# Causal attention: four heads on two halves of the array, maxima split in columns on GpSimd and sent in one transfer per half, queue order of the loads changed

### Which function is being tuned?

```python
q = _gelu(jnp.concatenate([q_c, q_r], axis=-1)).reshape(b, s, H, HD).transpose(0, 2, 1, 3)
k = _gelu(jnp.concatenate([k_c, k_r], axis=-1)).reshape(b, s, H, HD).transpose(0, 2, 1, 3)
scale = 1.0 / math.sqrt(HD)
scores = jnp.einsum('bhqd,bhkd->bhqk', q, k) * scale
causal = jnp.triu(jnp.ones((s, s), dtype=bool), k=1)
scores = jnp.where(causal[None, None], -jnp.inf, scores)
attn = jax.nn.softmax(scores, axis=-1)
out = jnp.einsum('bhqk,bhkd->bhqd', attn, v)
```

### What does the change do?

The 128 rows of query and key tiles become two groups of 64: two heads of a round in the upper rows, two in the lower, each with 48 rows of parts and its own three rows for the maxima. `score` and `shifted_score` use one group each, and `units` is reordered so that a score follows a shifted score of the other group. The mask of the first pass becomes two matmuls of 64 rows per diagonal block; that of the second is dropped, and GpSimd zeroes the exponentials above the diagonal (`clear`) before `weigh` reads them. GpSimd cuts the maxima while they still lie in columns; TensorE turns all pieces in one bf16 matmul, ScalarE copies them out as bf16, and one transfer per row group writes three rows. Query and key loads have semaphores of their own, are twice as many and half as large, and stand elsewhere in SyncE's queue: the second half's queries ahead of the maxima, its keys behind them. Setting up the masks is cut below.

```diff
 NG0 = H0 // G0
 TERMS = 6
 KQK = TERMS * HD0
-FULL = P - 3
+RG = 2
+ROWS = P // RG
+FULL = ROWS - 3
 
 
...
 
 def units(c):
 
-    return [(h, qt, k0, min((qt + 1) * P - k0, CH)) for h in range(G0)
-            for qt in range(c * TPC, (c + 1) * TPC) for k0 in range(0, (qt + 1) * P, CH)]
+    NP = G0 // RG
+    of = [[(r * NP + p, qt, k0, min((qt + 1) * P - k0, CH)) for k0 in range(0, (c + 1) * CH, CH)
+           for qt in range(c * TPC, (c + 1) * TPC) for p in range(NP)] for r in range(RG)]
+
+
+    return [u for n in range(0, len(of[0]), NP) for r in reversed(range(RG)) for u in of[r][n:n + NP]]
 
...
         sb = lambda name, shape, dt=FP: ctx.enter_context(nc.sbuf_tensor("at_" + name, shape, dt))
         sem = lambda name: take_semaphore(nc, g, "at_" + name)
         ps = g["ps"]
-        q_rows = [sb(f"q{i}", [P, 2, G0, CH], BF) for i in range(2)]
-        k_rows = [sb(f"k{i}", [P, G0, S], BF) for i in range(2)]
+        NP = G0 // RG
+        q_rows = [sb(f"q{i}", [P, 2, NP, CH], BF) for i in range(2)]
+        k_rows = [sb(f"k{i}", [P, NP, S], BF) for i in range(2)]
         values = [sb(f"v{i}", [P, TPB, G0, 32]) for i in range(2)]
-        above = sb("above", [P, P], BF)
-        below = sb("below", [P, P], BF)
-        mask32 = [sb(f"mask32{i}", [P, P]) for i in range(2)]
+        pick = sb("pick", [P, 2, P], BF)
+        above = sb("above", [P, 2, P], BF)
         part_max = [sb(f"pm{i}", [P, 2, G0 * TPC, 2]) for i in range(2)]
         neg_max = [sb(f"nm{i}", [P, G0 * TPC]) for i in range(2)]
-        max_row = [sb(f"mr{i}", [G0 * TPC, P]) for i in range(2)]
-        max_part = [sb(f"mp{i}", [G0 * TPC, 3, P], BF) for i in range(2)]
+        NG = NP * TPC
+        rest = [sb(f"re{i}", [P, 2, RG * NG]) for i in range(2)]
+        pieces = [sb(f"pc{i}", [P, RG, 3, NG], BF) for i in range(2)]
+        max_part = [sb(f"mp{i}", [RG * 3 * NG, P], BF) for i in range(2)]
...
         pv_of = lambda c, kt: c * TPC + kt
         SCORES = 3
-        SENT = 3 * 16
-        LOADED = (len(QRUNS) + len(KRUNS)) * 16
-
-        rows_loaded = [[sem(f"rl{i}{k}") for k in range(2)] for i in range(2)]
-        ones_set, masks_set, v_set, v_ready = sem("on"), sem("ms"), sem("vs"), sem("vr")
+        SENT = RG * 16
+        LOADED_Q, LOADED_K = RG * len(QRUNS) * 16, RG * len(KRUNS) * 16
+        row_half = lambda h: slice(h // NP * ROWS, (h // NP + 1) * ROWS)
+        row_group = lambda h: slice(h // NP * ROWS, h // NP * ROWS + FULL)
+
+        q_loaded = [[sem(f"lq{i}{k}") for k in range(2)] for i in range(2)]
+        k_loaded = [[sem(f"lk{i}{k}") for k in range(2)] for i in range(2)]
+        ones_set, masks_zero, masks_set, v_set, v_ready = sem("on"), sem("mz"), sem("ms"), sem("vs"), sem("vr")
...
-        nm_step, max_kept = sem("nq"), sem("mk")
+        nm_step, max_kept, cleared = sem("nq"), sem("mk"), sem("cl")
...
+        diagonal = lambda c, kt: c * TPC <= kt < (c + 1) * TPC
+        NDIAG = 2 * TPC
...
-                def load(it, side, part):
+                def load_q(it, side, part):
                     b, grp = it // NG0, it % NG0
-                    for op, runs in enumerate((QRUNS, KRUNS)):
-                        src = parts[op].rearrange("h t d k -> (t d) h k")
-                        row = 0
-                        for first, n in runs:
-                            rows = slice(row, row + n * HD0)
-                            dst = k_rows[side][rows, :, part * CH:(part + 1) * CH] if op else q_rows[side][rows, part, :, :]
-                            sp.dma_start(dst, src[first * HD0:(first + n) * HD0, bass.ds(grp * G0, G0),
-                                                  bass.ds(b * S + part * CH, CH)]).then_inc(rows_loaded[side][part], 16)
+                    src = parts[0].rearrange("h t d k -> (t d) h k")
+                    for r in range(RG):
+                        row = r * ROWS
+                        for first, n in QRUNS:
+                            sp.dma_start(q_rows[side][row:row + n * HD0, part, :, :],
+                                         src[first * HD0:(first + n) * HD0, bass.ds(grp * G0 + r * NP, NP),
+                                             bass.ds(b * S + part * CH, CH)]).then_inc(q_loaded[side][part], 16)
                             row += n * HD0
 
+                def load_k(it, side, part):
+                    b, grp = it // NG0, it % NG0
+                    src = parts[1].rearrange("h t d k -> (t d) h k")
+                    for r in range(RG):
+                        row = r * ROWS
+                        for first, n in KRUNS:
+                            sp.dma_start(k_rows[side][row:row + n * HD0, :, part * CH:(part + 1) * CH],
+                                         src[first * HD0:(first + n) * HD0, bass.ds(grp * G0 + r * NP, NP),
+                                             bass.ds(b * S + part * CH, CH)]).then_inc(k_loaded[side][part], 16)
+                            row += n * HD0
+
                 def send_max(it, side, c):
 
-                    sp.wait_ge(nmT_step, 10 * it + 5 * c + 5)
-                    for k in range(3):
-                        row = q_rows[side][FULL + k:FULL + k + 1, c, :, :]
-                        sp.dma_start(row.rearrange("o h (t q) -> o (h t) q", q=P), max_part[c][:, k, :]).then_inc(max_sent, 16)
+                    sp.wait_ge(max_kept, 2 * it + c + 1)
+                    for r in range(RG):
+                        rows = q_rows[side][r * ROWS + FULL:(r + 1) * ROWS, c, :, :]
+                        sp.dma_start(rows.rearrange("k h (t q) -> k (h t) q", q=P),
+                                     max_part[c][r * 3 * NG:(r + 1) * 3 * NG, :]).then_inc(max_sent, 16)
 
                 sp.wait_ge(ones_set, 4)
                 for it in range(2):
                     for part in range(2):
-                        load(it, it, part)
+                        load_q(it, it, part)
+                        load_k(it, it, part)
                 send_max(0, 0, 0)
 
                 def body(it, side, follow):
+                    if follow and later(it):
+
+                        sp.wait_ge(pv_done, NPV * it)
+                        load_q(it + 1, 1 - side, 1)
                     send_max(it, side, 1)
+                    if follow and later(it):
+                        load_k(it + 1, 1 - side, 1)
                     if follow:
                         send_max(it + 1, 1 - side, 0)
                     if follow > 1:
 
                         sp.wait_ge(pv_done, NPV * it + pv_of(1, TPC))
-                        load(it + 2, side, 0)
-                        sp.wait_ge(pv_done, NPV * (it + 1))
-                        load(it + 2, side, 1)
+                        load_q(it + 2, side, 0)
+                        load_k(it + 2, side, 0)
 
                 iterations(sp, body)
...
                 def cut(it, c):
 
-                    left, m = max_row[c][:, :], max_part[c]
-                    pool.wait_ge(max_kept, 2 * it + c + 1)
+                    n, m = neg_max[c][:, :], pieces[c]
+                    left = [rest[c][:, k, :].rearrange("p (r g) -> p r g", r=RG) for k in range(2)]
+                    pool.wait_ge(nm_ready, 2 * it + c + 1)
                     pool.sem_inc(pool_past, 1)
-
-                    ops = (lambda: nc.gpsimd.tensor_copy(m[:, 0, :], left),
-                           lambda: nc.gpsimd.tensor_tensor(left, left, m[:, 0, :], ALU.subtract),
-                           lambda: nc.gpsimd.tensor_copy(m[:, 1, :], left),
-                           lambda: nc.gpsimd.tensor_tensor(left, left, m[:, 1, :], ALU.subtract),
-                           lambda: nc.gpsimd.tensor_copy(m[:, 2, :], left))
-                    for n, op in enumerate(ops):
+                    if later(it):
+                        pool.wait_ge(nmT_ready, 2 * it + c - 1)
+                        pool.sem_inc(pool_past, 1)
+
+                    n = n.rearrange("p (r g) -> p r g", r=RG)
+                    ops = (lambda: nc.gpsimd.tensor_copy(m[:, :, 0, :], n),
+                           lambda: nc.gpsimd.tensor_tensor(left[0], n, m[:, :, 0, :], ALU.subtract),
+                           lambda: nc.gpsimd.tensor_copy(m[:, :, 1, :], left[0]),
+                           lambda: nc.gpsimd.tensor_tensor(left[1], left[0], m[:, :, 1, :], ALU.subtract),
+                           lambda: nc.gpsimd.tensor_copy(m[:, :, 2, :], left[1]))
+                    for k, op in enumerate(ops):
                         op().then_inc(nmT_step, 1)
-                        pool.wait_ge(nmT_step, 10 * it + 5 * c + 1 + n)
+                        pool.wait_ge(nmT_step, 10 * it + 5 * c + 1 + k)
                         pool.sem_inc(pool_past, 1)
+
+                def clear(it, c, kt):
+
+                    pool.wait_ge(p_ready, it * NU + BASE[c] + (kt + 1) * G0 + RING)
+                    pool.sem_inc(pool_past, 1)
+                    lo = kt * P - c * CH
+                    block = probs[pv_of(c, kt) % 3][:, :, lo:lo + P]
```

(99 more changed lines are left out.)

### Where does the old version spend its time?

One profiled execution on the slowest core, in us unless ns is written; L12 is line 12 of the kernel. 1 busy time (PEld: TensorE's weight loads), 2 busy tenths in 40 slices (PEclk: granted clock), 3 DMA queues, 4 the chain that ended last, 5 costly groups with the idle time before them and its releaser, 6 DMA issues. The chain is left out here.

```text
span 2723.1 us, 45585 instructions
## 1 busy us (share of the span) xinstructions
PE 2322.0 (85%) x14170; PEld 1163.8 (43%) x14170; DVE 1906.2 (70%) x2979; ACT 1343.7 (49%) x2916; POOL 1006.3 (37%) x911
## 2 busy tenths in 40 slices
PE   7399999998699999985877777768999797999887
PEld 3144444443444344331232323224666543666643
DVE  6787777773444444477998888967888535888833
ACT  4266666666422222237555454545666423666632
POOL 4411111112400000036666666656666324666511
PEclk9699999999599999987999999988999898999989
DMA  4300000000000000000000000010111000111101
GB/s 156 91 16 28 24 26 28 24 25 1 12 0 0 0 0 0 0 1 0 0 0 1 0 0 0 0 66 20 29 31 31 21 0 12 30 29 29 29 5 31
DMA packets 45034, 54.23 MB, mean 20 GB/s; under 512 B 8400, under 2 KB 36048, under 8 KB 44496
## 3 DMA queue, kind: packets, MB, share of 16 engines
q1 hardware_dynamic: 44880, 52.26, 7.0%
HBM read 25.63 MB, written 9.44 MB: 13 GB/s over the span
## 5 line engine op out<-in xcount | busy, mean ns | idle before, releaser
L832 DVE TENSOR_REDUCE at_pm<-ps 128x1 f32<-128x512 f32 (+3 forms) x768 | 383.9, 551 | 106.0 <-PE ps L662 67.4
L798 ACT ACTIVATE at_p<-ps 128x512 f32<-128x512 f32 (+3 forms) x768 | 336.3, 489 | 178.9 <-PE ps L684 126.4
L1679 POOL TENSOR_TENSOR sc_seen<-hT 128x1024 f32<-128x1024 f32 x128 | 301.0, 2352 | 185.9 <-DVE hT L1735 156.9
L1735 DVE TENSOR_TENSOR_SCAN hT<-sc_decay,ps 128x1024 f32<-128x1024 f32 x128 | 292.6, 2286 | 18.9 <-ACT sc_decay L1643 12.3
L1580 PE MATMUL ps<-sc_seen,ident 128*128 128x512 f32 x512 | 263.5, 639 | 37.1 <-POOL sc_seen L1679 27.5
L662 PE MATMUL ps<-at_k,at_q 125*128 125x512 bf16 (+3 forms) x768 | 251.4, 330 | 42.4 <-DMA at_k<-qk_parts 33.9
L681 PE MATMUL ps<-at_q,at_k 128*128 128x512 bf16 (+3 forms) x768 | 247.1, 327 | 3.0 <-ACT at_p L798 2.4
L1279 ACT ACTIVATE mi_gate<-ps,w_odd 128x512 f32<-128x512 f32 (+1 forms) x136 | 93.6, 688 | 312.5 <-PE ps L1228 296.2
L1648 ACT ACTIVATE hT<-ps 128x1024 f32<-128x1024 f32 x128 | 131.1, 1024 | 219.9 <-POOL sc_seen L1679 129.8
L2056 ACT ACTIVATE la_p<-ps,la_nm 128x128 f32<-128x128 f32 x512 | 182.5, 382 | 113.5 <-DVE la_nm L2114 113.5
L1304 DVE SCALAR_TENSOR_TENSOR mi_up<-ps,w_odd,mi_gate 128x512 f32<-128x512 f32 x128 | 96.0, 750 | 173.1 <-ACT mi_gate L1279 173.1
(11 more groups left out here) (297 smaller groups left out, 4897.2 us busy)
## 6 DMA issues: line engine op xcount, KB each, us to landing
la_vs<-la_v SPq DMA_DIRECT2D x128, 128.0 KB, 2.3
qk_parts<-pj_piece SPq DMA_DIRECT2D x56, 128.0 KB, 2.4
w_odd<-in_w_l1f SPq DMA_DIRECT2D x1, 4361.0 KB, 13.9
at_k<-qk_parts SPq DMA_DIRECT2D x32, 128.0 KB
w_odd<-in_w_l0f SPq DMA_DIRECT2D x1, 3313.5 KB, 16.1
at_q<-qk_parts SPq DMA_DIRECT2D x32, 96.0 KB
resid<-in_x SPq DMA_DIRECT2D x4, 512.0 KB, 7.1
at_q<-qk_parts SPq DMA_DIRECT2D x32, 64.0 KB
```

What stands on the lines that cost most here:

```text
L798: nc.scalar.activation(probs[pv_of(c, kt) % 3][:, h, lo:CH], ps[:, BANK_S2 + u % RING, 0:CH - lo], ACT.Exp, scale=HD0 ** -0.5).then_inc(p_ ...
L832: nc.vector.tensor_reduce(part_max[side][:, c, h * TPC + qt % TPC, k0 // CH:k0 // CH + 1], ps[:, BANK_S1 + u % SCORES, 0:n], axis=AX.X, op ...
L1679: nc.gpsimd.tensor_tensor(seen[n % 2][:, :], state[n % 2], c_rows[n % 2], ALU.mult).then_inc(weighed, 1)
L1735: nc.vector.tensor_tensor_scan(state[n % 2], decay[n % 2][:, :], flat(BANK_PUSH), 0.0, ALU.mult, ALU.add).then_inc(scanned, 1)
```

### What were the times without the change?

| what | value |
|---|---|
| time, median of 3 runs | 2719.28 us (2718.63 to 2724.11) |
| the profiled execution's own time | 2724.92 us |
| its span | 2723.1 us |
| TensorE busy over the span | 2322.0 us, 85% |
| VectorE, ScalarE, GpSimd busy | 70%, 49%, 37% |
| granted TensorE clock, mean | 0.944 |
| first and last shifted score (the attention) | 144.3 and 658.6 us |

### Faster or slower?

The edit cost 1.6% of the run time.

| | before | after |
|---|---|---|
| median | 2721.29 us (2718.63 to 2724.11, 4 runs) | 2763.06 us (2760.71 to 2770.99, 4 runs) |
| span of the profiled execution | 2723.1 us | 2758.5 us |
| its granted clock, mean | 0.944 | 0.924 |
| first to last shifted score | 144.3 to 658.6 us | 140.7 to 694.5 us |
| a round, mean of the middle ones | 32.6 us | 35.5 us |

The change made the kernel slower, by 1.6%: ratio 1.0157, 95% interval 1.0139 to 1.0174. The loss lies in the attention, which takes 554 us from its first to its last shifted score where it took 514.

What follows compares the result with a forecast made beforehand. TensorE was taken to bound the kernel; with the score passes overlapped, VectorE's 24.9 plus 2.5 us make 27.4 a round, 5.0 less, times 16 is 80 us. 2719 less 80 is 2639 us, between 2605 and 2690.

Steps and rivals of the forecast that it cites:

- The halves of the array work at once: In the two score passes: products on opposite row halves of the array overlap, as column strips do; no row showed it.
- That takes some 9.5 us of TensorE's 19 off the path, and 5.0 us off a round: Score passes with mask products take 19 of 32.4 us; each half then carries about 9.5, TensorE falls to roughly 22.
- VectorE's 24.9 us a round becomes the floor, and 2.5 us cover the rest: VectorE's 24.9 us bound each round; 2.5 added for zeroing waits and late maxima transfers make 27.4, 5.0 less.
- The weighting product waits 0.3 us eight times a round for the zeroing: GpSimd's zeroing, about 0.6 us, holds the weighting product some 0.3 us beyond ScalarE's queue, eight times a round.
- The maxima's transfers land 0.5 to 1 us late: In the load queue, six query loads at about 0.65 us an issue delay the maxima's two transfers by 0.5 to 1 us.
- The clock stays: The prediction states nothing about the clock and gives it no time.
- The strongest other way, 2757 us: Row halves do not overlap: TensorE's 19 us stay, eight waits add 2.4 us a round, 38 in all; slower 0.09.

### Why was the prediction wrong: late keys, and a floor that nothing reaches?

The forecast was 2639 us by overlapping the two score passes on opposite halves of the array; the kernel took 2763.06 us, 42 more than before.

The kernel repeats sixteen rounds, and a round has twelve key tiles. In each tile TensorE makes shifted scores, from which ScalarE takes the exponentials, and between them scores of the next round, from which VectorE takes the maxima.

**The main cause of the loss is the load queue.** Splitting the array's rows in two doubled the load instructions for the same bytes. Ten of them stood behind one wait in SyncE's queue, each about 0.65 us to issue; the last keys landed at 530.4 us, and the round that needs them had begun at 527.7. In eleven rounds TensorE stood 2.3 to 3.7 us, and the granted clock was at 1.2 GHz around each of these stalls, seven times for about 7 us and four times for 3.4. Sending six of the ten earlier, with nothing else changed, took the kernel to 2733.24 us: 30 of the 42 us. A middle round went from 35.5 us to 32.9, where it had taken 32.6 before. From the other side, doubling the load instructions of the kernel before, with nothing else changed, made it 78 us slower, 2802.06 us; there TensorE waited 45.7 us for the maxima behind the loads and 19.0 us for keys.

**The other 12 us went when the scores for VectorE were ordered otherwise, for the larger part, it seems, through the clock.** (They are 9 us by the ratio to the kernel before in the same session, 1.0034.) The new order puts sixteen 512-column scores in a row. With the loads early and wide and narrow scores mixed, the kernel took 2721.20 us, the time of before (ratio 0.9998, 0.9982 to 1.0013). Spells at 1.2 GHz in the middle rounds went from 34 to 20 us, while a full-clock round shortened by 0.2 us only. Most of the remainder, though, does not lie in the middle rounds: with early loads alone they took 4 us more in all than before, and the last round 10 us more, 37.2 instead of 27.2, as it ran at the lower clock from its fifth microsecond on. With the order mixed as well it took 29.1. No run separates the clock from the order, nor from TensorE's wait of 8.7 us in all for GpSimd's pieces of the maxima, which both kernels have and the one before has not.

Step by step:

- *The halves of the array work at once.* Right. A shifted score and a score of the other half both start at 500.87 us in the changed kernel. The Trainium skill, "TensorE: Matmul & The Clock Gate", Part 3, The mechanism, has matmuls of different row groups overlap; the trace agrees.
- *That takes some 9.5 us of TensorE's 19 off the path, and 5.0 us off a round.* The mechanism was right, the size wrong. With the loads early and most of the overlap taken away (one pair in seven of opposite halves, not six), a full-clock round took 33.16 us instead of 32.20: it is worth 1.0. TensorE was busy 31.8 of 32.4 us before, and I took that for the bound; but the record of a 512-column score lasts 0.38 us where the next matmul can start 0.21 us behind it, so a wait of up to 0.17 us between two of them leaves no idle time in the profile. A busy share of 98% did not show that throughput bound the kernel; whether it did so before, beside VectorE, no run tests.
- *VectorE's 24.9 us a round becomes the floor, and 2.5 us cover the rest.* Right engine, wrong size: this is the term that failed by most. Its own parts, eight waits of 0.3 us and maxima 0.5 to 1 us late, add up to 2.9 to 3.4, not 2.5. With the late keys and the low clock out of the way a round took 32.2 us, 7.3 above those 24.9, not 2.5. Over sixteen rounds the 4.8 us between 27.4 and 32.2 make 77 of the 124 us by which the forecast missed (an estimate from these two lengths). When VectorE read half of each score, its busy time fell by 8.5 us and the round by 3.0, to 29.2, still 12.9 above its 16.3. When ScalarE did half of each exponential, the round stayed at 32.1. So VectorE holds the round, but not by its sum; I read it as a matter of when it frees its three banks within TensorE's one fixed order, which no run isolates.
- *The weighting product waits 0.3 us eight times a round for the zeroing.* It did not: TensorE waited 0.9 us for it in the whole stage, as the product stands late enough in TensorE's order. With the loads early, and again with the product moved ahead of the fourth shifted score, such waits came up, 3.5 and 18.9 us in all, and the second of these kernels took 2763.26 us.
- *The maxima's transfers land 0.5 to 1 us late.* Wrong transfer. The six query loads ahead of the maxima did no harm: the changed kernel has no wait of TensorE for the maxima's transfers. The queries and keys of the round after next, behind a later wait in the same queue, came late: the keys landed 2.7 us after the round that needs them had begun. I had the price of an issue, 0.65 us, and counted the issues at one place of the queue instead of at each wait.
- *The clock stays.* Not said, but assumed: the forecast has no term for it. Before, the clock was full from the first to the last shifted score; after, it was at 1.2 GHz for 89 us of the middle rounds.
- *The strongest other way, 2757 us*, lies near the measured 2763, but by luck, as its mechanism isn't there: the halves do overlap, and the zeroing isn't waited for.

What stays open: why the round stays 7.3 us above VectorE's sum; what bounds it at 29.2 us once VectorE does half; and why the clock falls where it does. TensorE's busy share of a full-clock round doesn't tell: low spells came with most of the overlap taken away, at 94%, and none in the kernel with half the maxima, at 92%.

### What carries over to other kernels?

A change that splits tiles can multiply the transfers' instructions, as it did here: for every wait in the queue, count the issues behind it, at the price that the trace shows for one, against the time until the first user. A high busy share of a pipelined engine is no proof that its throughput is the bound; halve the work of each engine in turn (half the maxima gave 65 us, half the exponentials 5 at most) before rebuilding the layout for one of them. Where one in-order engine feeds two others through short rings, don't take the busiest one's sum for the round: here it was 24.8 us and the round 32.2.

### What did the runs show of the hardware?

- In the changed kernel an issue in SyncE's queue cost about 0.65 us (4.03 us for six), against about 2 us from issue to landing. The Trainium skill, "DMA: Bandwidth & Descriptors", Issuing engines are not separate DMA queues, calls the sequencer's time to start a transfer usually small relative to the transfer itself; for these loads of 16 to 64 KB it was a third of it, ten in a row took 7.1 us, and the measurement decides.
- Behind a gap of 2.3 us in the changed kernel TensorE's granted clock went to 1.2 GHz for 7 us (0.51 in the stretch from 531.1 to 538.0 us). With the loads early it also fell, for 3.4 us at a time, in rounds in which TensorE had no gap over 0.6 us.
- Matmuls on rows 0 to 63 and 64 to 127 of the array start in the same 0.01 us (both at 500.87 us).
